# Attention scores on 64-row halves, two heads at once, in units of two PSUM banks

### Which function is being tuned?

```python
scores = jnp.einsum('bhqd,bhkd->bhqk', q, k) / jnp.sqrt(hd)          # 16 heads, hd = 16
scores = jnp.where(causal, -jnp.inf, scores)
attn = jax.nn.softmax(scores, axis=-1)
out = jnp.einsum('bhqk,bhkd->bhqd', attn, v)
x = _layernorm(x + out.reshape(B, S, D) @ Wp.T)
# router: softmax of x @ router_w.T, best 2 of 8, weights normalised
h = jax.nn.silu(g) * u            # g, u: x against gate_w, up_w of every expert
out = jnp.einsum('eth,te->th', jnp.einsum('eti,ehi->eth', h, down_w), coeff)
x = _layernorm(x + out)
```

### Which lines change?

A stack now holds four heads for each of two 64-row halves: rows 0 to 47 are the three blocks of useful rows, 48 holds the first and 49 the second part of the maxima, and rows 64 to 113 are the same for another head. There are four stacks, one per pair of groups, and none is filled twice. Five units of two banks replace eleven units of one bank in each pass. In each unit one matmul of half a goes to bank a. The mask is added by a matmul of an identity with a mask in bf16, and VectorE takes plain maxima over both banks. Each part of a group's maxima goes by two DMAs. S1 runs nine units ahead of S2, and both passes share three units of PSUM. The loads of x, of the down weights and of the gate and up weights are placed after other groups, in smaller pieces.

```diff
-PARTS = ((0, 1, 0), (2, 2, 3))
-MAXROW = 96
-SLOT = [0, 1, 2, 3, 0, 1, 2, 0]
-SLOTS = 4
+HALF = P // 2
+HI_ROWS = 3 * HD
+ROWS = HI_ROWS + 2
+CHUNKS = B * KC
+FILL_OF = [0, 1, 2, 2, 3, 4, 5, 5]
...
-UNITS1 = [(3, [h]) for h in range(4)] + [(2, [h]) for h in range(4)] + [(1, [0, 1]), (1, [2, 3]), (0, [0, 1, 2, 3])]
-UNITS2 = [(3 - t, hs) for t, hs in UNITS1]
+UNITS1 = [(0, ((3, 0),)), (1, ((3, 0),)), (0, ((2, 0), (0, 384))), (1, ((2, 0), (0, 384))), (None, ((1, 0),))]
+UNITS2 = [(0, ((0, 0),)), (1, ((0, 0),)), (0, ((1, 0), (3, 384))), (1, ((1, 0), (3, 384))), (None, ((2, 0),))]
...
-LEAD = NU + 8
+LEAD = 9
...
+        if s >= NU and s % NU == 0 and s <= G * NU:
+            plan += [("NM", s // NU - 1, 0), ("NL", s // NU - 1, 0)]
...
+SCORES = [s for s in PLAN if s[0] in ("S1", "S2")]
+LAST_S1 = SCORES.index(("S1", G - 1, NU - 1))
+UNIT_OF = {}
+for n, s in enumerate(SCORES):
+    UNIT_OF[s] = n % 3 if n <= LAST_S1 else 1 + (n - LAST_S1) % 2
...
+            def fill(f):
+
+                g = FILL_OF.index(f)
+                b, c = g // NQ, g % NQ // 2
...
+                    parts = (slice(1, 3), slice(0, 3, 2), slice(1, 4, 2))[n]
+                    for a in range(2):
+                        if c == 0:
+                            r, heads = HALF * a + HALF // 2 * (g % 2), slice(2 * (g % 2), 2 * (g % 2) + 2)
+                            src = qk[b][r:r + HALF // 2, parts, c, :]
+                        else:
+                            heads = slice(0, QH)
+                            src = qk[b][HALF * a:HALF * a + HALF, parts, c, :]
+                        row = HALF * a + HD * n
+                        sp.dma_start(stack[2 * b + c][row:row + HD, heads, :, :].bitcast(F32),
+                                     src.bitcast(F32)).then_inc(filled[f], 16)
...
-                    sp.dma_start(stack[SLOT[g]][MAXROW + n:MAXROW + n + 1, 1, :, :].bitcast(F32),
-                                 nm[n][:, :].bitcast(F32)).then_inc(nm_in[n], 16)
+                    row = HI_ROWS + n
+                    for p in range(2):
+                        sp.dma_start(stack[g // 2][row:row + HALF + 1:HALF, 2 * (g % 2) + p, 1, :].bitcast(F32),
+                                     nm[n][2 * NT * p:2 * NT * p + 2 * NT, :].bitcast(F32)).then_inc(nm_in[n], 16)
...
-                    for m, h in enumerate(heads):
-                        scores = s1_bank[n % 3][:, m * w:m * w + w]
-                        last = nc.vector.tensor_tensor_reduce(scores, scores, mask[:, S - w:S], 1.0, MASKED, ALU.add,
-                                                              ALU.max, mx[:, g % 2, h, t:t + 1])
+                    for t, col in blocks:
+                        w = P * (t + 1)
+                        if p is None:
+                            src = scores[:, :, :].rearrange("p a (q n) -> p a q n", q=2)
+                            last = nc.vector.tensor_reduce(mx[:, g % 2, :, :, t].rearrange("p q a -> p a q"), src, axis=AX.X, op=ALU.max)
+                        else:
+                            last = nc.vector.tensor_reduce(mx[:, g % 2, p, :, t], scores[:, :, col:col + w], axis=AX.X, op=ALU.max)
...
+            def unit_free(step):
+
+                before = BEFORE[step]
+                if before is None and UNIT_OF[step] == 2:
+                    pe.wait_ge(qk_lo, 4)
+                elif before is not None and before[0] == "S1":
+                    pe.wait_ge(s1_read, NU * before[1] + before[2] + 1)
+                elif before is not None:
+                    pe.wait_ge(exp_done, NU * before[1] + before[2] + 1)
...
-                        last = nc.tensor.matmul(s1_bank[n % 3][:, m * w:m * w + w],
-                                                stack[SLOT[g]][0:MAXROW, 1, h, t * P:t * P + P],
-                                                stack[SLOT[g]][0:MAXROW, 0, h, 0:w], start=True, stop=True)
+                    for t, col in blocks:
+                        w = P * (t + 1)
+                        for q in range(2) if p is None else (p,):
+                            for a in range(2):
+                                rows, h = slice(HALF * a, HALF * a + HI_ROWS), 2 * (g % 2) + q
+                                to = col if p is not None else q * w
+                                nc.tensor.matmul(scores[:, a, to:to + w], stack[g // 2][rows, h, 1, t * P:t * P + P],
+                                                 stack[g // 2][rows, h, 0, 0:w], start=(to == 0), stop=False,
+                                                 skip_group_check=True)
+                    for a in range(2):
+                        if p is None:
+                            diag = scores[:, a, :].rearrange("p (q n) -> p q n", q=2)[:, :, P:2 * P]
+                            last = nc.tensor.matmul(diag, ident_b[:, :], mask[:, :, :], start=False, stop=True,
+                                                    skip_group_check=True)
+                        else:
+                            n = len(blocks)
+                            last = nc.tensor.matmul(scores[:, a, S - n * P:S], ident_b[:, :],
+                                                    mask[:, 0:n, :].rearrange("p q n -> p (q n)"), start=False, stop=True,
+                                                    skip_group_check=True)
...
-                    for m, h in enumerate(heads):
-                        last = nc.tensor.matmul(s2_bank[n % 3][:, m * w:m * w + w],
-                                                stack[SLOT[g]][0:MAXROW + 2, 0, h, j * P:j * P + P],
-                                                stack[SLOT[g]][0:MAXROW + 2, 1, h, j * P:S], start=True, stop=True)
+                    for j, col in blocks:
+                        w = S - P * j
+                        for q in range(2) if p is None else (p,):
+                            for a in range(2):
+                                rows, h = slice(HALF * a, HALF * a + ROWS), 2 * (g % 2) + q
+                                to = col if p is not None else q * w
+                                last = nc.tensor.matmul(scores[:, a, to:to + w], stack[g // 2][rows, h, 0, j * P:j * P + P],
+                                                        stack[g // 2][rows, h, 1, j * P:S], start=True, stop=True)
...
```

More of the change, by code:

```diff
@@ L88, in make_plan @@
 def make_plan():
[L90 to L99, removed]
+    plan = [(step, 0, n) for n in range(4) for step in ("PROJ", "PL")] + [("V", 0, 0), ("V", 0, 1)]
+    projections = {4: ("PROJ", 1, 0), 5: ("PL", 1, 0), 6: ("PROJ", 1, 1), 7: ("PL", 1, 1), 11: ("PROJ", 1, 2), 12: ("PL", 1, 2),
+                   13: ("PROJ", 1, 3), 14: ("PL", 1, 3), 16: ("V", 1, 0), 18: ("V", 1, 1)}
+    links = {(5, 0): 1, (5, 1): 2, (5, 2): 3, (5, 3): 5, (6, 0): 7, (6, 1): 8, (6, 2): 9, (6, 3): 10, (6, 4): 11, (7, 0): 12}
+    to_do = chain(0)
     for s in range(G * NU + LEAD):
@@ L109, in make_plan @@
             plan.append(("S2", g, u))
-            if g >= 1 and u in PV_UNITS:
-                plan.append(("PV", g - 1, PV_UNITS.index(u)))
-            if g >= 1 and u == 8:
-                plan.append(("OC", g - 1, 0))
[L114 to L118, removed]
-                plan.append(("GU", 0, 0))
[L120 to L127, removed]
+            if u == 4:
+                plan.append(("PV", g, 0))
+            if g >= 1 and u in (0, 1, 2):
+                plan.append(("PV", g - 1, u + 1))
+            if g >= 1 and u == 2:
+                plan.append(("OC", g - 1, 0))
+            if g >= 1 and u == 4:
+                plan.append(("OT", g - 1, 0))
+            while (g, u) in links and len(chain(0)) - len(to_do) < links[g, u]:
+                plan.append(to_do.pop(0))
+            if g == 7 and u == 2:
+                plan.append(("GU", 0, 0))
+            if NU * 4 + 3 <= s - LEAD < NU * 4 + 3 + PIECES:
+                plan += [("GH", 0, s - LEAD - NU * 4 - 3), ("GL", 0, s - LEAD - NU * 4 - 3)]
+            if (g, u) in ((4, 0), (4, 1), (4, 2), (5, 0), (5, 1), (5, 2)):
+                n = 3 * (g - 4) + u
+                plan += [("WH", 0, n), ("WL", 0, n)]
+        if s >= NU and s % NU == 0 and s <= G * NU:
+            plan += [("NM", s // NU - 1, 0), ("NL", s // NU - 1, 0)]
+    assert not to_do
+    plan += [("SG", 0, 0), ("GT", 0, 0)]
+    plan += [("PV", G - 1, 1), ("PV", G - 1, 2), ("PV", G - 1, 3), ("OC", G - 1, 0)]
     plan += [("GU", 0, 1), ("SG", 0, 1), ("GT", 0, 1), ("CB", 0, 0), ("OT", G - 1, 0), ("HL", 0, 0)]
@@ L155 @@
 PLAN = make_plan()
-EARLY = {s: n for n, s in enumerate([s for s in PLAN[:PLAN.index(("S2", 0, 0))] if s[0] in ("PROJ", "V")])}
+EARLY = {s: n for n, s in enumerate([s for s in PLAN[:PLAN.index(("S2", 0, 0))] if s[0] in ("PROJ", "V") and s[1] == 0])}
 LATE = [s for s in PLAN if s[0] in ("PROJ", "V") and s not in EARLY]
-EARLY_QK = sum(s[0] == "PROJ" for s in EARLY)
-EARLY_V = len(EARLY) - EARLY_QK
+SCORES = [s for s in PLAN if s[0] in ("S1", "S2")]
[3 more added lines that the diff above has]
```

(92 more changed lines are left out.)

157 lines of the change are left out of this document (78 added, 79 removed).

### What does the profiler show before the change?

How to read it: one execution, slowest core, us unless ns; L and a number is a source line. 1 busy time by engine, 2 the same in 40 slices (tenths; PEclk the granted TensorE clock), 3 DMA queues, 4 the chain that set the end, 5 groups by cost and what they waited for, 6 DMA issues and landing times.

```text
span 223.4 us, 3073 instructions
## 1 busy us (share of the span) xinstructions
PE 191.6 (86%) x1027; PEld 127.1 (57%) x1027; DVE 130.7 (59%) x438; ACT 85.5 (38%) x172; POOL 57.9 (26%) x91
## 2 busy tenths in 40 slices
PE   5995988869999199997389867999999999999980
PEld 1454645455576054755247534546888878877780
DVE  6433699564768244987135963413447739398544
ACT  2130213543666134877142867184411422123210
POOL 8987000130222201322032883038002000020002
PEclk9997998895899656999769999799999999999998
DMA  5489955969059920006300000000000000002002
GB/s 150 180 129 117 118 69 90 227 237 112 3 174 198 148 53 0 6 3 100 43 6 2 1 1 4 0 0 0 3 0 0 1 3 1 0 0 97 0 0 94
DMA packets 6668, 13.24 MB, mean 59 GB/s; under 512 B 1398, under 2 KB 1654, under 8 KB 6390
## 3 DMA queue, kind: packets, MB, share of 16 engines
q1 hardware_dynamic: 6364, 12.51, 29.8%
q10 hardware_dynamic: 288, 0.52, 0.8%
HBM read 5.51 MB, written 1.05 MB: 29 GB/s over the span
## 4 chain that ended last, share of the span: by engine, by line
PE 67%; DMA 13%; DVE 11%; issue 3%; SPq 2%; ACT 2%; POOL 0%; DVEq 0%
PE bank L876 15%; PE bank L805 9%; PE bank L766 9%; PE bank L910 7%; PE bank L793 7%; DMA own_slots<-qk 5%; PE bank L747 5%; DVE bank L594 4%; DMA x1T<-nm_hi 4%; PE bank L829 3%; SPq L333 2%; DMA early<-wqkv_dram 2%; PE bank L753 2%; PE bank L888 2%; DMA own_slots<-nm_lo 2%
## 5 line engine op out<-in xcount | busy, mean ns | idle before, releaser
L594 DVE CUSTOM_DVE_ANT_0 bank<-bank,mask 128x512 f32<-128x512 f32 (+3 forms) x128 | 59.8, 517 | 31.5 <-PE bank L766 29.8
L499 ACT ACTIVATE pt<-bank 128x512 f32<-128x512 f32 (+1 forms) x88 | 47.1, 562 | 39.5 <-PE bank L793 38.9
L766 PE MATMUL bank<-own_slots 96*128 96x512 f32 (+3 forms) x112 | 37.5, 403 | 9.8 <-DMA own_slots<-qk 7.7
L427 POOL TENSOR_SCALAR_AFFINE_SELECT pt<-pt 128x512 f32<-128x512 f32 x32 | 20.1, 636 | 97.6 <-ACT pt L499 97.6
L876 PE MATMUL bank<-x1T,qk 128*128 128x512 f32 x144 | 36.3, 402 | 0.0
L766 PEld LDWEIGHTS bank<-own_slots 96*128 96x128 f32 x112 | 21.6, 216 | 24.0 <-DVE mx L594 10.1
L793 PE MATMUL bank<-own_slots 98*128 98x512 f32 (+3 forms) x112 | 33.1, 358 | 1.8 <-DMA own_slots<-nm_lo 1.7
L876 PEld LDWEIGHTS bank<-x1T,qk 128*128 128x128 f32 x144 | 26.8, 192 | 7.7 <-issue 2.1
L805 PE MATMUL bank<-pt,vv 128*32 128x512 f32 (+3 forms) x256 | 27.8, 515 | 0.2 <-ACT ot L506 0.2
L793 PEld LDWEIGHTS bank<-own_slots 98*128 98x128 f32 x112 | 20.2, 199 | 5.3 <-issue 2.4
L910 PE MATMUL bank<-own_slots 128*128 128x256 f32 x144 | 20.3, 290 | 0.2 <-DVE own_slots L707 0.2
(11 more groups left out here) (94 smaller groups left out, 210.5 us busy)
## 6 DMA issues: line engine op xcount, KB each, us to landing
own_slots<-qk SPq DMA_DIRECT2D x42, 128.0 KB, 5.3
early<-wgu_dram SPq DMA_DIRECT2D x1, 1536.0 KB, 9.2
x<-x_dram SPq DMA_DIRECT2D x1, 1024.0 KB, 7.2
out_dram<-x SPq DMA_DIRECT2D x4, 256.0 KB, 2.7
x1T<-qk SPq DMA_DIRECT2D x6, 128.0 KB, 4.8
wd_raw<-wd_dram SPq DMA_DIRECT2D x1, 768.0 KB, 9.9
early<-wqkv_dram ACTq DMA_DIRECT2D x2, 256.0 KB, 5.6
early<-xT_dram SPq DMA_DIRECT2D x2, 256.0 KB, 5.3
```

What stands on the lines that cost most here:

```text
L427: nc.gpsimd.affine_select(out=v, in_=v, compare_op=ALU.is_ge, fill=0.0, base=0, pattern=[[0, QH], [1, P]], channel_multiplier=-1).then_inc ...
L499: nc.scalar.activation(pt[:, g % 2, heads[0]:heads[-1] + 1, SEG[j]:SEG[j] + w], s2_bank[n % 3][:, 0:w * len(heads)].rearrange("p (h n) -> ...
L594: last = nc.vector.tensor_tensor_reduce(scores, scores, mask[:, S - w:S], 1.0, MASKED, ALU.add, ALU.max, mx[:, g % 2, h, t:t + 1])
L766: last = nc.tensor.matmul(s1_bank[n % 3][:, m * w:m * w + w], stack[SLOT[g]][0:MAXROW, 1, h, t * P:t * P + P], stack[SLOT[g]][0:MAXROW, 0, ...
```

### What were the times without the change?

| | us |
|---|---|
| median of 3 runs (lowest, highest) | 225.59 (220.9, 227.93) |
| span of the profiled execution | 223.4 |
| TensorE matmuls busy | 191.6 (86%) |
| TensorE weight loads busy (beside matmuls) | 127.1 |
| VectorE busy | 130.7 (59%) |
| ScalarE busy | 85.5 (38%) |
| GpSimd busy | 57.9 (26%) |
| mean granted clock of TensorE | 0.911 |

### What happened to the run time?

Change in run time: +2.5%.

The kernel after takes 228.79 us (median of 4, 224.75 to 230.3) against 225.48 us before (median of 4, 220.9 to 227.93) on the same chip. The ratio is 1.0248, with a 95% interval of 1.0145 to 1.0352: slower by 1.5 to 3.5%, where 198 us were forecast. The execution that was profiled is the fastest of the four, 224.75 us. A ratio with an interval compares undisturbed executions alone, and a median takes all.

What follows compares the result with a forecast made beforehand. From about 20 to 150 us no single engine was full: TensorE, VectorE and ScalarE ran in lockstep with three transfer waits. Gains of 8 (waits), 10 (VectorE) and 13 (scores) less 4 (clock) made 27, so 198 us, range 184 to 214.

Steps and rivals of the forecast that it cites:

- Halves side by side save 35 us of scores: TensorE's scores, 37.5 and 33.1 us, halve, saving 35; mask matmuls give back about 8; 13 us lies on the path.
- The four quarters of the weighted sum: Model for the halves: 32-column quarters already run side by side, 256 of 515 ns each taking only 27.8 us together.
- VectorE's maxima shrink to 50 us: VectorE's 59.8 us of maxima become about 50, as 128 masked operations become 56 plain ones.
- the 17.9 us of accumulator reads: VectorE loses these reads entirely; with the shorter maxima, about 10 us of that lies on the path.
- Of 18 us of stands for transfers, 8 go: Waits for two rows of maxima and a slot refill, 18 us, fall by 8; some 10 us of maxima waits stay.
- The refill's 4.96 us: Wait for refilling a reused slot, 4.96 us, expected to go because no slot is reused.
- A lower clock costs 4 us: Less work per wait lowers the density of matmuls; the second pass loses perhaps 4 us to the clock.
- The strongest way to end slower: All eight groups stand 4.64 us for maxima, halves run serially, clock falls: about 247 us; slower by over 2%, chance 0.07.

### Why was the prediction wrong?

The forecast was 198 us, a gain of 27; measured were 228.79 us against 225.48, a ratio of 1.025. The main cause is that TensorE sets the time of a group of four heads and the change left it no shorter. A group that waits for no transfer took 9.2 us at full clock before, with TensorE busy for all of it, and 9.5 us after, with TensorE busy for 9.2. The halves saved 1.9 us of scores in it, the mask matmuls took 1.8 back, and the transposes cost 0.4 more. The clock does not explain it: with TensorE kept busy through its stands by idle matmuls, which leaves little low clock in either kernel, the kernel before took 213.98 us and the kernel after 220.85 us. Set against the unfilled kernel before that ran beside each, that is a difference of some 4.5 us, and only an estimated 2 to 3 us of it is clock.

- *Halves side by side save 35 us of scores, mask matmuls give 8 back, and 13 of the rest lies on the path: wrong, and the step that failed.* Counted from each start to the start of the next work, a group held 6.1 us of scores before and 4.2 after, and 1.8 us of mask matmuls (0.3 of it a wait for VectorE). For eight groups at this rate that is an estimated 15 us saved and 14 given back. Two sizes were wrong. First, the forecast halved busy time, 37.5 and 33.1 us, in which each short matmul's latency is counted; from start to start the scores of eight groups take an estimated 49 us at full clock. Secondly, the halves do overlap, two matmuls of 512 columns in 0.50 us, but the work behind such a pair starts 0.43 us after it, and behind a single head's 512 columns of the old kernel 0.23 us where the same shape follows, so two heads cost 0.43 instead of 0.47. At most changes between 64-row, 128-row and 32-column matmuls the weight loader idles for 0.21 to 0.25 us until the work ahead is done, and the load of 0.11 to 0.19 us that follows is covered by nothing. The four quarters of the weighted sum, which the forecast took as its model, run eight matmuls of one shape in a row and pay the change once.
- *VectorE's maxima shrink to 50 us and the 17.9 us of accumulator reads go, with 10 us on the path: wrong.* The maxima take 49.4 us as forecast. But the reads had run beneath the masked operations, both together 62.5 us, so 13 us went and not 28. And the path was wrong: in a group without waits for transfers VectorE was busy for 8.4 of 9.2 us before and 7.1 of 9.5 after, so it was the limit in neither. Taking work from TensorE instead does not help at once either. Without the mask matmuls the groups took 9.3 and 9.4 us, at a granted clock of 0.95 and 0.87, with TensorE standing 0.3 to 0.7 us at a time for VectorE's reductions, since both passes share three units. That kernel took 223.2 us.
- *Of 18 us of stands for transfers, 8 go: wrong.* The refill's 4.96 us went, but the transfers of maxima in the chain of waits grew from 4.64 and 8.50 us to 8.67 and 10.30 us. TensorE itself stood 11.9 us for the three before and 9.9 us for the two after. No bytes had gone: 12.5 MB still pass one queue. Blocks of 256 KB now take 11.4 us to land, where blocks of 128 KB took 5.3, and the maxima pass the same queue. With the maxima on ScalarE's own queue the kernel after took 230.0 us and the kernel before 227.3 us, no faster than without; but the long transfer of the kernel before took 8.46 us there too, so this does not show what the stands cost.
- *A lower clock costs 4 us: the right sign, and a larger theme than forecast.* Between 20 and 150 us the granted clock averaged 0.83 after and 0.86 before, which at levels of 1.0 and 0.5 is 44 and 36 us at 1.2 GHz. Filling the stands took 33 us of low clock from the kernel after for 7.9 us of time, and 25 us from the kernel before for 9.2: 0.24 to 0.37 us per us. At that price the 8 us more cost an estimated 2 to 3 us. Each kernel loses 8 to 9 us in all behind its stands: filling them brought 228.8 to 220.9 us after and 223.2 to 214.0 us before. The Trainium skill has the rule behind this in "TensorE: Matmul & The Clock Gate", What's actually happening: the default state is throttled, and activity releases the throttle. The runs agree, with 33 and 25 us less at the lower clock once the stands were filled. The same page of the Trainium skill prices throttled time, under Terms, at that time times one minus the clock's share, by which 33 us would be worth about 17 us by estimate; 7.9 were measured, and the measurement decides.
- *The strongest way to end slower, 247 us through a stand in every group, the halves one after the other, and the clock: not what happened.* Only two transfers of maxima left TensorE standing long, 4.45 and 5.42 us, and the halves overlap.

What stays open is how the gap at a change of shape would fall if the mask were added once for several units, how much of the remaining 216.85 us (no masks, stands filled) the sharing of three units costs, and what the new places of the bulk loads did by themselves. None of these was tried.

### What carries over to other kernels?

Before pricing a split of matmuls into halves, find one unstalled stretch at full clock, see which engine has no gap in it, and measure from start to start; summed busy times of short matmuls contain latency that nothing can halve. Count the changes of shape as well as the columns: here every unit went from 64 rows to 128 and to 32 columns, and a pair of halves cost 0.43 us where two single matmuls cost 0.47. Whether halves pay where many of one shape follow each other was not tried here. Where TensorE must stand for microseconds, idle matmuls into a bank that is overwritten next were worth more here than the whole change: 9.2 us in the kernel before, a ratio of 0.9627 (0.9497 to 0.9756).

### What did the hardware show that was not expected?

A stand of 5 us was followed by 20 us at half clock although TensorE was full again after the first 2; with the stand filled, that stretch kept full clock. Making TensorE's work lighter lowered the clock: without the mask matmuls the time at 1.2 GHz between 20 and 150 us rose from 44 to 65 us, so a good part of the saved work came back as slower work. And moving the transfers of maxima (4 KB each after, 8 KB before) to another engine's queue made neither kernel faster (230.0 and 227.3 us against 228.8 and 225.5); the longest of them still took 8.46 us in the kernel before, against 8.50.
